# Edge sorting in a graph network: the slot matmuls of a block go ahead of its degree matmuls

### What does this kernel compute?

```python
edge_index = jnp.stack([src, dst])
h = jnp.maximum(_layernorm(x, axis=-1), 0.0)
x = x + _L0_gnn_ref(h, edge_index, W1, b1, W2, b2)      # two GCN convolutions
h = jnp.maximum(_layernorm(x, axis=-1), 0.0)
x = x + _L1_gnn_ref(h, edge_index, W_neigh, b_neigh, W_edge, b_edge, W_lin, b_lin)

def gcn_conv(x, edge_index, W, b):                      # src, dst with a loop on every node
    deg = segment_sum(ones, dst)
    dinv = where(deg > 0, rsqrt(maximum(deg, 1.0)), 0.0)
    h = x @ W
    return segment_sum(h[src] * (dinv[src] * dinv[dst])[:, None], dst) + b

# second layer: h = features @ W_neigh.T + b_neigh; per edge |h[dst] - h[src]| and h[src],
# a linear map of both, summed by dst and divided by the count of edges
```

### What does the change do?

In `fill` the slot matmuls, their wait and their signal `q_slot` come first. The wait for the degree codes (`q_code`), the degree matmuls and their signal `q_deg` follow. The slot matmuls get `skip_group_check=True`. `leave` copies both results, so ScalarE now waits for both signals ahead of it. No instruction that computes is added or removed.

```diff
                             pe.wait_ge(q_ohr, b + 1)
                             pe.wait_ge(q_val, 2 * b + 2)
+                            wait(pe, q_tab, b - 1)
+                            for j in range(WIN):
+                                last = nc.tensor.matmul(
+                                    pS[p][:, 0:2 * NB].rearrange("p (v s) -> p v s", v=2), ohr[p][:, j, :],
+                                    val[p][:, :, j, 0:NB], start=j == 0, stop=j == WIN - 1,
+                                    skip_group_check=True)
+                            last.then_inc(q_slot, 1)
                             pe.wait_ge(q_code, 2 * b + 2)
-                            wait(pe, q_tab, b - 1)
                             for j in range(WIN):
                                 last = nc.tensor.matmul(pS[p][0:HI, GC // 2:GC // 2 + LO], ohH[p][:, j, :],
                                                         ohL[p][:, j, :], start=j == 0, stop=j == WIN - 1,
                                                         skip_group_check=True)
                             last.then_inc(q_deg, 1)
-                            for j in range(WIN):
-                                last = nc.tensor.matmul(
-                                    pS[p][:, 0:2 * NB].rearrange("p (v s) -> p v s", v=2), ohr[p][:, j, :],
-                                    val[p][:, :, j, 0:NB], start=j == 0, stop=j == WIN - 1)
-                            last.then_inc(q_slot, 1)
...
                         def leave(b, p):
                             act.wait_ge(q_slot, b + 1)
+                            act.wait_ge(q_deg, b + 1)
                             nc.scalar.activation(deg8[:, ds(b * LO, LO)], pS[p][0:HI, GC // 2:GC // 2 + LO],
                                                  ACT.Copy).then_inc(q_degout, 1)
```

### What did one profiled run look like?

The page is one execution under the profiler, slowest core; times in us unless marked ns, Lnnn a source line. Parts: engine busy times, 40 slices in busy tenths (PEclk is TensorE's granted clock), DMA queues, the critical chain, the costliest instruction groups (busy, mean ns, idle before and its releaser), DMA issues. The chain is left out here.

```text
span 3086.8 us, 79855 instructions
## 1 busy us (share of the span) xinstructions
PE 2765.8 (90%) x30272; PEld 2312.5 (75%) x30272; DVE 2576.7 (83%) x2853; ACT 1631.5 (53%) x2721; POOL 39.6 (1%) x50
## 2 busy tenths in 40 slices
PE   5777775699999979997888999999999999999996
PEld 4666664466666668885557888888888888888885
DVE  8888888599999956666338999999999999999997
ACT  1111111288888830001336777777777777777773
POOL 1000000000000000000000000000000000000003
PEclk8777786699999989998789999999999999999998
DMA  2000000043433448883014444444444444445443
GB/s 72 3 3 3 3 3 2 0 165 158 166 162 159 166 133 280 276 277 100 35 49 141 113 112 113 112 112 113 113 113 113 113 112 112 115 111 113 113 104 130
DMA packets 170408, 339.06 MB, mean 110 GB/s; under 512 B 34786, under 2 KB 133226, under 8 KB 170346
## 3 DMA queue, kind: packets, MB, share of 16 engines
q1 hardware_dynamic: 168474, 337.63, 37.6%
q10 hardware_dynamic: 1872, 0.59, 0.1%
HBM read 248.24 MB, written 89.92 MB: 110 GB/s over the span
## 5 line engine op out<-in xcount | busy, mean ns | idle before, releaser
L1577 PE MATMUL pD<-nega,pick 128*128 128x128 bf16 x7203 | 797.9, 220 | 9.5 <-DVE pick L1490 9.5
L1580 PE MATMUL pD<-gp,pick 128*128 128x128 bf16 x7203 | 794.9, 219 | 0.0
L1593 PE MATMUL pAg<-msg,put 128*128 128x512 f32 x2401 | 643.4, 407 | 2.4 <-DVE msg L1511 2.4
L1577 PEld LDWEIGHTS pD<-nega,pick 128*128 128x128 bf16 x7203 | 494.1, 98 | 90.8 <-issue 80.3
L1641 ACT ACTIVATE msg<-pD 128x896 fp32r<-128x896 f32 x343 | 315.7, 920 | 373.8 <-PE pD L1580 373.8
L1580 PEld LDWEIGHTS pD<-gp,pick 128*128 128x128 bf16 x7203 | 503.8, 98 | 0.0
L1593 PEld LDWEIGHTS pAg<-msg,put 128*128 128x128 f32 x2401 | 426.2, 189 | 79.7 <-issue 3.0
L1507 DVE TENSOR_TENSOR msg<-pD,msg 128x896 fp32r<-128x896 f32 x343 | 374.5, 1092 | 119.6 <-ACT msg L1641 117.9
L1498 DVE TENSOR_TENSOR put<-iotaF,slotA 128x896 fp32r<-128x896 f32 x343 | 372.3, 1086 | 0.0
L1511 DVE SCALAR_TENSOR_TENSOR msg<-pD,msg 128x896 fp32r<-128x896 f32 x343 | 370.8, 1081 | 0.0
L1233 ACT ACTIVATE b_area<-b_pA 128x1024 bf16<-128x1024 f32 (+1 forms) x364 | 310.8, 884 | 81.5 <-PE b_pA L1164 79.5
(11 more groups left out here) (198 smaller groups left out, 2637.1 us busy)
## 6 DMA issues: line engine op xcount, KB each, us to landing
pick<-slot_rows SPq DMA_DIRECT2D x686, 224.0 KB, 3.6
adj<-b_area SPq DMA_DIRECT2D x84, 896.0 KB, 3.6
g_ring<-adj SPq DMA_DIRECT2D x84, 512.0 KB, 4.4
g_ring<-adj SPq DMA_DIRECT2D x84, 384.0 KB, 4.2
outer<-h_yo SPq DMA_DIRECT2D x13, 512.0 KB, 2.6
gp<-outer SPq DMA_DIRECT2D x9, 512.0 KB, 5.2
out<-f_w SPq DMA_DIRECT2D x12, 256.0 KB, 2.3
f_yb<-outer SPq DMA_DIRECT2D x4, 512.0 KB, 5.8
```

The source lines that it names most:

```text
L1577: nc.tensor.matmul(pD[p][:, k, :], pick[c][:, k * P:(k + 1) * P], nega[q][:, t, :], start=t == 0, stop=False)
L1580: last = nc.tensor.matmul(pD[p][:, k, :], pick[c][:, COLS + k * P:COLS + (k + 1) * P], gp[:, c * CH + k, t, :], start=False, stop=t == 2)
L1593: last = nc.tensor.matmul(pAg[q][:, :, :, :].rearrange("p t v d -> p (t v d)"), put[p][:, k, :], msg[p][:, k, :, :, :].rearrange("p t v d ...
```

### How fast was the old version?

| | |
|---|---|
| time of the profiled execution | 3088.62 us |
| its span | 3086.8 us |
| mean granted TensorE clock, whole span | 0.926 |
| sorting stage: `slots` (L398), first and last start | 54.3 and 506.7 us, 49 times |
| 300 to 400 us: TensorE matmuls busy | 76.16 us, granted clock 0.76 |
| 300 to 400 us: VectorE busy | 85.57 us |
| 300 to 400 us: ScalarE busy | 14.27 us |
| slot matmuls (L488) of two neighbouring blocks | 3.12 us and 2.72 us |
| degree matmuls (L483) of the same blocks | 1.05 us and 1.05 us |

### What was predicted before the run?

The sorting stage was taken as bound by a loop of VectorE and TensorE: 50 us from VectorE alone, 36 us after ScalarE's chain, little lost to the clock, so 3089.6 - 35 = 3055 us, range 3044 to 3068 us.

### Did it help?

The kernel now needs 1.7% less time.

The changed kernel took 3037.42 us, median of four executions (3035.97 to 3042.47); the kernel before took 3089.91 us in four. The ratio is 0.9831, with a 95% interval of 0.9819 to 0.9844: 52.5 us faster. The forecast was 3055 us with a range of 3044 to 3068 us, so the kernel is faster, as forecast, but the gain is one and a half times the 35 us that were forecast.

A forecast was written before the change was run, and what follows sets the result against it.

The forecast's parts named there:

- The loop that bounds the stage: Sorting stage: VectorE's `values` waits for the slot matmuls; taking out 1.05 us of degree matmuls gives VectorE alone 50 us.
- The term of the clock: Slot matmuls, 2.72 or 3.12 us, may take the longer time in every block: up to 10 us lost, little expected.
- The cap by ScalarE: ScalarE's `leave`, `keys`, `double` start no earlier, so `slots` waits: 36 us gained instead of 50, 0.74 us a block.
- The rival that the clock falls through the whole stage: Sorting stage: fill, counts and ScalarE's chain stretch by over 0.75 us a block; about 3092 us; no separate chance.

### Why the prediction named the right side and too small a gain

**The main cause.** The change made the kernel 52.5 us faster (3089.91 to 3037.42 us) by two effects in the sorting stage. The forecast had 35 us: 36 us for the first effect, and about 1 us of loss where the second one stands. The slot matmuls of a block end without the 1.05 us of degree matmuls ahead of them, so VectorE may write the next `values` sooner. That is worth 34 us: with the slot matmuls still leading, but `values` released only at the end of the whole fill, the kernel took 3071.6 us, against 3037.4 us. And the new order gets TensorE a higher granted clock. That is worth 19 us: the same kernel, with nothing released earlier, is that much below the 3090.9 us of the kernel before on the same chip. The stage's granted clock is 0.85 to 0.87 there, and was 0.76 to 0.78 before the change; the slot matmuls take 2.49 us on average in place of 2.93. The two prices hold for these steps in this order; they share VectorE's one wait, so they are not independent.

**The loop that bounds the stage: right.** The forecast said that VectorE's `values` waits in every block until TensorE has read its buffer, and that nearly all of the 1.05 us counts because `ranks` ends just before. The wait fell from 63.9 us over the stage to 7.2 us. All of the gain lies in this stage: the last `slots` starts 52.5 us earlier, at 454.2 us after 506.7, and nothing later moved. The size of this term was right where the clock was low. In blocks whose slot matmuls had a granted clock under 0.55, the time from the end of one `slots` to the start of the next fell from 7.09 (26 blocks) to 6.38 us (13 blocks): 0.71 us, beside the 0.74 us of the forecast. That the whole stage gave 34 us, beside the forecast's 36, is in part luck: with the late release the wait that could be won was only 43.3 us, because the slot matmuls were shorter, and ScalarE's chain took back less than forecast.

**The term of the clock: wrong in sign, and the step that failed.** The forecast took the slot matmuls' 2.72 and 3.12 us as the two prices that there are and feared only that more blocks would take the longer one. It put that at a cost of up to 10 us and entered about 1 us; measured was a gain of 19 us. At 2.72 us the granted clock was 0.59, at 3.12 us 0.50: both are mostly low-clock prices. At a granted clock of 1.00 (2.4 GHz) the same 36 matmuls take 1.75 us; at 0.50 (1.2 GHz) they take 3.12 us; a group with both levels lies between. In the kernel before no block of 47 had the short time and 23 were above 3.0 us; in the changed kernel 13 had the short time and 12 were above 3.0 us, and the mean fell from 2.93 to 2.39 us. The stage's mean clock of 0.76 hid this. Over the slot matmuls alone the granted clock was 0.55 in the mean of 47 blocks, and 0.75 over the narrow degree matmuls ahead of them, which gain nothing from it (1.05 to 1.06 us at either level). With the slot matmuls leading, theirs was 0.73 (0.70 where nothing was released earlier). That the clock has these two levels is also what the Trainium skill says in "TensorE: Matmul & The Clock Gate", Part 1; and its section "Wait — 56ns, not 53.3ns?" gives a floor of about 25 ns from the start of one matmul to the next, however few its columns. The traces agree with both: no group of slot matmuls is outside 1.75 to 3.12 us, and a degree matmul takes 1.05 us / 36 = 29 ns at either level, just above that floor.

**How much the clock can be worth here.** Twenty matmuls that compute nothing, put into TensorE's idle time ahead of each fill, made the old order 48 us faster (3090.9 to 3042.4 us) with no reordering: the slot matmuls took 1.76 us in 37 of 47 blocks. The same matmuls in the new order gave 3020.4 us: 8.02 us a block with VectorE busy for 100.00 of 100 us. So with the clock held high in both, the order is worth 3042.4 - 3020.4 = 22 us, and the 52.5 us measured were order and clock together.

**The cap by ScalarE: right in kind, sized twice too large.** The forecast held the end of the fill, and so the start of `leave`, fixed, and took 50 - 36 = 14 us off for it, 0.3 us a block. But the fill as a whole got 0.54 us shorter, because its slot matmuls did, so `leave` starts at 3.80 us after the end of `slots`, not at 4.29. The change brought waits of `slots` for ScalarE in 16 blocks, 5.3 us in all, and none behind the 13 blocks with the short slot matmuls. With ScalarE's `keys` taken out of that chain the kernel took 3029.6 us, 7.8 us less, an upper bound since the clock rose there too.

**The rival that the clock falls through the whole stage: did not come.** The forecast priced it at 3092 us. The stage's clock went up, from 0.76 to 0.81 in the stretch from 300 to 400 us and from 0.78 to 0.88 from 100 to 200 us.

**What stays open.** Why the order gives a better clock was not isolated. The runs show the side of it twice: 3071.6 against 3090.9 us, and, with one VectorE copy more per block in both orders, 3095.8 against 3108.9 us, at a granted clock of 0.81 to 0.84 against 0.76 (200 to 400 us). Whether its size depends on the length of a block is open too: 19 and 13 us do not differ clearly. Before the change TensorE was idle for 2.14 us and then had 1.05 us of narrow matmuls before the wide ones; after it the wide ones stand right behind the idle time. Which of this moves the clock was not tried.

### What carries over to other kernels?

When one group of matmuls frees a buffer that another engine waits for and a second group does not, put the first group first and give each its own signal: up to the whole length of the second group comes off the loop, as far as the other engine does nothing but wait in that time. (Here 1.05 us a block would be 50 us; the order gave 34 us with the mixed clock and 22 us with the clock held high, where less of the wait was left.) Before pricing a chain that holds wide matmuls, read the granted clock in exactly their stretch, not in the stage: a group at 0.5 can take 1.8 times as long as at 1.0 (3.12 against 1.75 us), and a change of timing can give that back. If a loop leaves TensorE idle in every round and the clock is low in the part that counts, matmuls that compute nothing are a cheap test of what the clock is worth.

### What was not expected of the hardware?

More work made the kernel faster: 20 extra matmuls a block, 1.29 us each time, took 48 us off the old order and 17 us off the new one. The order of two groups with the same matmuls moved the mean granted clock of a stage from 0.76 to 0.78 up to 0.85 to 0.87, with `values` and `leave` still waiting for the end of both groups. And the narrow matmuls (16 columns) took 1.05 to 1.06 us for 36 at a granted clock of 1.00 and of 0.50 alike, so a high clock gains them nothing.
